# Order of the first loads: up_w ahead of the hypernetwork weights, norm_w on another queue

## What was changed

All four pieces of up_w are issued right behind the first piece of x, gate rows ahead of val rows in each half, and each with a semaphore of its own; the first Wdd and Wdu chunks follow them. The transposes of a piece wait for that piece alone. norm_w is issued from ScalarE's queue, behind cond, instead of from SyncE's.

```diff
-        s_up_in = [sem(f"s_up_in{k}") for k in range(2)]
+        s_up_in = [sem(f"s_up_in{k}") for k in range(2 * CH)]
...
             load_x(0)
-            sp.dma_start(norm_sb[:, :, :], norm_w.rearrange("(k p) h -> p k h", p=P)).then_inc(s_norm_in, 16)
-            for g in range(2):
-                sp.dma_start(up_nat_v[:, 0, g], up_v[0][:, g]).then_inc(s_up_in[0], 16)
+            for c in range(CH):
+                for g in (1, 0):
+                    sp.dma_start(up_nat_v[:, c, g], up_v[c][:, g]).then_inc(s_up_in[2 * c + 1 - g], 16)
             load_d(0, 0)
             load_u(0, 0)
-            for g in range(2):
-                sp.dma_start(up_nat_v[:, 1, g], up_v[1][:, g]).then_inc(s_up_in[1], 16)
             sp.dma_start(wd_nat[:, :], Wd).then_inc(s_base_in, 16)
...
             act.dma_start(cond4[:, :], cond[None, :, :].to_broadcast((G, B, H))).then_inc(s_cond_in, 16)
+            act.dma_start(norm_sb[:, :, :], norm_w.rearrange("(k p) h -> p k h", p=P)).then_inc(s_norm_in, 16)
...
                 blk, kd = up_block(k)
-                pe.wait_ge(s_up_in[k // (UPN // 2)], 16 * 2)
+                pe.wait_ge(s_up_in[k // KD], 16)
```

## The program it belongs to

```python
# layer 0: RMS norm with a conditioned scale, gated MLP, quantised down projection
scale = cond @ norm_w.T + 1.0                       # norm_w [256, 64]
h = x * (scale[:, None, :] * rsqrt(mean(x * x, -1) + 1e-6))
val, gate = split(h @ up_w.T, 2, -1)                # up_w [2048, 256]: val rows 0..1023, gate rows 1024..2047
h = val * gelu(gate)
x = act_quant(h) @ weight_quant(down_w).T + x       # down_w [256, 1024]
# layer 1: adapter whose weights a hypernetwork makes for each batch element
Wd_b = Wd + 0.1 * (cond @ Wdd.T + bdd).reshape(B, 128, 256)    # Wdd [32768, 64], 8 MB
Wu_b = Wu + 0.1 * (cond @ Wdu.T + bdu).reshape(B, 256, 128)    # Wdu [32768, 64], 8 MB
x = x + relu(x @ Wd_b.T + bd) @ Wu_b.T + bu
```

## Baseline

| what | value |
|---|---|
| time, median of 3 runs | 227.62 us (226.98 to 227.7) |
| span of the profiled execution | 226.0 us |
| PE busy | 210.6 us (93%) |
| VectorE (DVE) busy | 184.7 us (82%) |
| ScalarE (ACT) busy | 77.2 us (34%) |
| chain that ended last, by engine | DVE 50%, PE 31%, issue 8%, DMA 5%, ACT 5% |
| up_w issues (x4, 512 KB each) | median 7.7 us from issue to landing |

### Profiler output for the unedited kernel

The page is one execution under the profiler, slowest core; times in us unless marked ns, Lnnn a source line. Parts: engine busy times, 40 slices in busy tenths (PEclk is TensorE's granted clock), DMA queues, the critical chain, the costliest instruction groups (busy, mean ns, idle before and its releaser), DMA issues.

```text
span 226.0 us, 4300 instructions
## 1 busy us (share of the span) xinstructions
PE 210.6 (93%) x1421; PEld 172.7 (76%) x1421; DVE 184.7 (82%) x304; ACT 77.2 (34%) x168; POOL 29.9 (13%) x65
## 2 busy tenths in 40 slices
PE   6998998998989898989898989898989899999995
PEld 5887887887878787878787878787878787865662
DVE  2499899998999899989998999889898989874233
ACT  4137596813131312222222222222221222244352
POOL 2200540072010111101020202020201010110100
PEclk9999999999999999999999999999999999999999
DMA  5999944252616170708080807070706120207233
GB/s 164 346 353 377 346 107 166 45 187 40 195 28 204 21 211 9 223 1 231 0 232 0 232 0 222 11 213 19 207 25 171 61 46 3 46 1 125 83 100 118
DMA packets 38014, 29.20 MB, mean 129 GB/s; under 512 B 18420, under 2 KB 33652, under 8 KB 38004
## 3 DMA queue, kind: packets, MB, share of 16 engines
q1 hardware_dynamic: 37872, 29.04, 44.4%
q10 hardware_dynamic: 132, 0.03, 0.1%
HBM read 22.77 MB, written 2.10 MB: 110 GB/s over the span
## 4 chain that ended last, share of the span: by engine, by line
DVE 50%; PE 31%; issue 8%; DMA 5%; ACT 5%; DVEq 1%; SPq 1%
DVE tr_d L561 15%; PE gen_ps L814 12%; DVE amax L672 9%; DVE WuT L584 7%; DVE hid L594 6%; PE val_ps L781 4%; PE gate_ps L781 4%; DVE WdT L576 4%; ACT hT_hi L393 3%; DMA x1T<-in_L_cond_up_w 3%; DMA qT<-q 2%; DVE tr_u L571 2%; DVE upT_lo L612 2%; PE val_ps L904 2%; PE gate_ps L904 2%
## 5 line engine op out<-in xcount | busy, mean ns | idle before, releaser
L814 PEld LDWEIGHTS gen_ps<-cdiag,tr_d 128*128 128x128 f32 x256 | 29.8, 192 | 14.1 <-issue 14.1
L814 PE MATMUL gen_ps<-cdiag,tr_d 128*128 128x128 f32 x256 | 32.3, 279 | 8.1 <-DVE WuT L584 7.9
L411 ACT ACTIVATE hidr<-hid,istep 128x1024 f32<-128x1024 f32 x16 | 18.4, 1150 | 56.8 <-DVE istep L678 56.8
L825 PEld LDWEIGHTS gen_ps<-cdiag,tr_u 128*128 128x128 f32 x256 | 29.9, 192 | 5.5 <-issue 5.3
L561 DVE STREAM_TRANSPOSE tr_d<-nat_d 128x512 f32<-128x512 f32 x32 | 33.1, 1113 | 0.0
L825 PE MATMUL gen_ps<-cdiag,tr_u 128*128 128x128 f32 x256 | 32.2, 279 | 0.7 <-DVE WdT L576 0.3
L571 DVE STREAM_TRANSPOSE tr_u<-nat_u 128x512 f32<-128x512 f32 x32 | 32.8, 1102 | 0.0
L326 POOL TENSOR_TENSOR x_sb<-x,bu_sb 128x256 f32 (+1 forms) x16 | 11.8, 735 | 141.7 <-DVE x L605 141.7
L781 PE MATMUL gate_ps<-upT_hi,hT_hi 128*128 128x512 f32 x64 | 27.9, 436 | 0.0
L781 PE MATMUL val_ps<-upT_hi,hT_hi 128*128 128x512 f32 x64 | 25.5, 399 | 0.0
L781 PE MATMUL gate_ps<-upT_hi,hT_lo 128*128 128x512 f32 x64 | 25.5, 398 | 0.0
(11 more groups left out here) (112 smaller groups left out, 280.1 us busy)
## 6 DMA issues: line engine op xcount, KB each, us to landing
nat_d<-in_L_cond_Wdd SPq DMA_DIRECT2D x16, 512.0 KB, 3.4
nat_u<-in_L_cond_Wdu SPq DMA_DIRECT2D x16, 512.0 KB, 4.2
x1T<-in_L_cond_up_w SPq DMA_DIRECT2D x4, 512.0 KB, 7.7
out<-x_sb SPq DMA_DIRECT2D x16, 128.0 KB, 1.7
x_sb<-in_x SPq DMA_DIRECT2D x1, 1536.0 KB, 14.0
down_nat<-in_L_cond_down_w SPq DMA_DIRECT2D x1, 1024.0 KB, 9.1
x_sb<-in_x SPq DMA_DIRECT2D x2, 256.0 KB, 4.7
qT<-q SPq DMA_TRANSPOSE x16, 3.1
```

What stands on the lines that cost most here:

```text
L411: nc.scalar.activation(hidr[:, :], hid[:, :], ACT.Copy, scale=istep[:, :], bias=ROUND).then_inc(s_hidr, 1)
L814: last = nc.tensor.matmul(gen_ps[:, at:at + P], tr_d[:, k, q, kd * P:kd * P + P], cdiag[:, k, :, :].rearrange("p g b -> p (g b)"), start=k ...
L825: last = nc.tensor.matmul(gen_ps[:, q * P:q * P + P], tr_u[:, k, q, :], cdiag[:, k, :, :].rearrange("p g b -> p (g b)"), start=k == 0, sto ...
```

## A guess before measuring

The start-up chain was taken to set the pace in the first 14 us. norm_w's +0.3 to +0.7 us, less 0.23 us from the up_w wait, gave about +0.2 us: 227.8 us, range 227.0 to 228.8.

## Timing with the edit

The edit cost 1.8% of the run time.

| | before | after |
|---|---|---|
| time, median of 4 runs each | 227.66 us (226.98 to 228.12) | 231.91 us (231.76 to 232.11) |
| ratio, 95% interval | | 1.0183 (1.0158 to 1.0209) |
| span of the profiled execution | 226.0 us | 230.4 us |
| PE busy | 210.6 us | 211.2 us |
| DVE busy | 184.7 us | 184.9 us |

The account below looks back on a forecast made before the run.

Parts of the forecast that it names:

- The start-up chain sets the pace: First 14 us: a start-up chain beside a full load stream; shifting the first up_w transpose carries nearly whole to the end.
- The up_w wait of 6.58 us: Wait for the two leading up_w pieces, 2.33 to 8.92 us: only its tail counts, returning at most 0.23 us.
- the term for norm_w: TensorE's start: norm_w issued 0.6 us later, sharing transfers with up_w, used at 4.5 to 5.0 us; costs +0.3 to +0.7 us.
- The strongest way to slower: Rival: norm_w or first hypernetwork chunk late, shifting everything behind by 1 us or more; 228.9 us; slower had chance 0.3.
- The first half: Rival's norm_w case: in small packets beside a full up_w stream, it lands over 1 us later.
- The second half: Rival's other case: the first hypernetwork chunk arrives after 14 us, shifting everything behind by 1 us or more.
- The hypernetwork chunks are not wanted before 13.83 us: VectorE wants these weights at 13.83 and 15.91 us; behind 1 MB more, some 3 us, they land near 12 to 13.

## Review

### Why the prediction was wrong

The main cause: norm_w, a load of 64 KB that TensorE needs for its first transposes, was moved to ScalarE's queue, where it landed 6.55 us after the start of its issue instead of 2.6 us, because loads of up_w had been issued ahead of it and around it and kept the same 16 DMA engines busy. TensorE's first transposes moved from 4.24 to 8.69 us, and nearly all of those 4.45 us came through to the end: the kernel became slower by 4.25 us (231.91 against 227.66). With norm_w's move alone the kernel took 231.69 us; with the new order of up_w alone it took 227.43 us beside 228.04 of the kernel before.

1. *The start-up chain sets the pace, and a shift of it carries nearly whole to the end.* Right in the main: +4.45 us at TensorE's first transposes was +4.42 us at VectorE's first hypernetwork chunk and +4.4 us in the span. But it did not go through unchanged. At the first up_w transpose it was +3.98 us, and 0.44 us were lost again behind it as the third and fourth group of up_w transposes took 1.06 and 1.04 us instead of 0.64 and 0.60, for a reason that no run shows.

2. *The up_w wait of 6.58 us is worth only 0.23 us, as TensorE is busy with its own start until then.* Right that only its tail counts, but the tail was worth twice as much: from TensorE's first transposes to the first up_w transpose it was 4.72 us in the kernel before, and 4.25 us both in the change and with the new order of up_w alone, 0.47 us less. With the new order alone TensorE's start itself came 0.14 us later, so that the first up_w transpose began at 8.63 instead of 8.96 us and the span was 0.5 us shorter; the ratio of the times, 0.9982 (0.9961 to 1.0003), does not settle it. In the change the slower transposes of step 1 took the gain back.

3. *norm_w goes out 0.6 us later and shares the transfers, so that TensorE starts on it at 4.5 to 5.0 us.* This is the step that failed: the term for norm_w, put at +0.3 to +0.7 us, measured +4.45 us. The issue did start 0.67 us later (2.00 instead of 1.33). But the prediction took the second queue as one that is served beside the first from the moment of its issue. From 4.0 to 4.5 us, over 1.5 us after the issue had ended, none of the packets of norm_w's transfer ran in the trace while SyncE's queue filled the engines; they came in number after 5.0 us. Two single runs, in which SyncE issued nothing more until norm_w had landed, show the price of what stands ahead: with only x ahead of it norm_w took 2.17 us from issue, with 512 KB of up_w more it took 3.69 us. That is 1.52 us for the piece, and most of its packets ran before norm_w's. The change measured 6.55 us, 2.86 us more, and norm_w's move alone 6.14 us. In both a second piece of up_w had also begun to be issued before norm_w, and other loads followed. The rest fits the stretch after 5.0 us of the change, where norm_w's packets ran among those of these loads (78 among 157 of SyncE's queue from 6.0 to 6.5 us, 13 among 189 from 7.5 to 8.0 us), but no run isolated it.

   The Trainium skill, page "DMA: Bandwidth & Descriptors", section "Issuing engines are not separate DMA queues", states that DMAs issued by different engines run on the same 16 DMA engines, and that issuing on several saves only sequencer time. The runs agree: on the same queue norm_w took 2.17 us with up_w held back and 6.55 us with up_w issued around it, so the other queue gave it no road of its own. The Trainium skill, same page, section "Queues, rings and completion order", states that each DMA engine goes round robin between the queues it has work for, a packet at a time. The mixed packets after 5.0 us agree with that; the stretch from 4.0 to 4.5 us, with 174 packets of SyncE's queue and none of norm_w's, does not look like a prompt turn, and there the measurement decides.

4. *The strongest way to slower: norm_w lands over 1 us late beside a full up_w stream, 228.9 us.* The first half named the right place at about a quarter of its size: norm_w landed about 4.6 us later (8.55 against 1.33 + 2.6 = 3.9). It stood as a rival, with 0.3 for slower beside 0.5 for the same, and the forecast did not go by it. The second half, a late hypernetwork chunk, did not come about in the change.

5. *The hypernetwork chunks are not wanted before 13.83 us and can bear 1 MB more ahead of them.* Right: with the new order of up_w alone VectorE took the first chunk at 13.42 us without a wait. The margin was small, though, some 0.3 us: the chunk was issued at 4.05 us and landed 9.1 us later. Where up_w and all behind it were held back until 4.20 us, the chunk came at 14.7 us and VectorE waited 1.21 us for it.

### What to carry to other kernels

A small load on another engine's queue does not get past a big one that was issued before it, as far as these runs show: price it as standing behind the bytes issued just before it (1.52 us for 512 KB here), and beyond that as sharing the engines with what follows. So the small operand that heads the start-up chain is issued first, ahead of the bulk loads: with the new order of up_w the kernel took 227.43 us with norm_w ahead of up_w, and 231.91 us with norm_w on the other queue. Before reordering loads, list for each who waits for it first, and how much there is to win or to lose: here the wait for up_w was worth 0.47 us, and norm_w, which landed at 3.9 us and was used at 4.24, had some 0.3 us to give.

### What the runs showed of the hardware

What was issued around it set a 64 KB load's latency over a factor of three, with queue and issue time unchanged: 2.17 us from issue to landing with 256 KB ahead and 3.69 us with 768 KB ahead, nothing more being issued until it had landed, and 6.55 us with all of up_w issued around it. cond, on the same queue but with its issue begun ahead of up_w's, lost far less: it landed at 3.66 us with up_w held back and at 4.09 us in the change. How the DMA engines choose between the two queues, and why norm_w's last packets ran only after 8.0 us in the change, is open.
